# Mixing eight experts as one base expert plus seven weighted differences, with the expert biases carried in the last row of the weights

## The edit

With weights that sum to one, the mixture is the eighth expert's output plus the weighted differences of the other seven to it. The setup subtracts the eighth expert's weights from the other seven. TensorE multiplies a tile by three differences in one bank (384 columns) and four in the other (512), and, once a group, each tile by the eighth expert itself (128 columns, three products) into the bank where the biases' matmul went. VectorE weighs three, ScalarE four. Because normalised channels sum to zero, each weight's last row is subtracted from its other rows; the last input channel is then set to 1 and the last row of the weights holds the biases. The transposing, splitting and matmul of the weights for the biases go. The setup gets transfers for the rows (`wlast` spreads eight rows of 512 B over 127 partitions), a wait ahead of them in SyncE's order, and two more subtractions of 1024 elements on GpSimd.

```diff
-    HALF = E // 2
+    BASE = E - 1
+    DV, AV = BASE // 2, BASE - BASE // 2
...
-        ys = wk[:, 0:R * HALF * C].rearrange("p (r n) -> p r n", r=R)
+        ys = wk[:, 0:R * AV * C].rearrange("p (r n) -> p r n", r=R)
...
-        W_SCALE, W_HIGH, SPREAD_LOW, TURN_W, W_COPY, BIAS, START_SUM = 14, 12, 12, 8, 9, 3, 3
+        BASE_MM, START_SUM = 3, 3
...
-            sp.dma_start(eb_raw[0:96], bass.AP(tensor=expert_b.tensor, offset=0, ap=[[0, 3 * R], [C, E], [1, C]]))\
-              .then_inc(maxima_in, 16)
+            sp.dma_start(eb_raw[0:E], expert_b).then_inc(maxima_in, 16)
...
+            sp.wait_ge(abs_ready, 1)
+            sp.wait_ge(rows_zero, 1)
+            sp.dma_start(we_raw[C - 1:C].rearrange("p e c -> p (e c)"),
+                         bass.AP(tensor=expert_b.tensor, offset=0, ap=[[E * C, 1], [1, E * C]])).then_inc(rows_in, 16)
+            for p0, p1 in ((0, 112), (112, C - 1)):
+                sp.dma_start(wlast[p0:p1], bass.AP(tensor=expert_w.tensor, offset=(C - 1) * C,
+                                                   ap=[[0, p1 - p0], [C * C, E], [1, C]])).then_inc(rows_in, 16)
+            sp.dma_start(rwlast[:, :], bass.AP(tensor=router_w.tensor, offset=(C - 1) * E, ap=[[0, 128], [1, E]]))\
+              .then_inc(rows_in, 16)
...
+            g.memset(wlast[:, :, :], 0.0).then_inc(rows_zero, 1)
...
-            prepared(g.tensor_scalar(we_sc, we_raw, inv[:, EW:EW + 1], KSC, ALU.mult, ALU.mult))
+            prepared(g.tensor_tensor(we_sc, we_raw, wlast[:, :, :], ALU.subtract))
+            prepared(g.tensor_tensor(we_sc[:, 0:BASE], we_sc[:, 0:BASE],
+                                     we_sc[:, BASE].unsqueeze(1).broadcast_to([128, BASE, C]), ALU.subtract))
+            prepared(g.tensor_scalar(we_sc, we_sc, inv[:, EW:EW + 1], KSC, ALU.mult, ALU.mult))
             prepared(g.tensor_copy(weh[:, :, :], we_sc))
             prepared(g.tensor_tensor(wel[:, :, :], we_sc, weh[:, :, :], ALU.subtract))
-            prepared(g.tensor_scalar(rw_sc, rw_raw, inv[:, RW:RW + 1], KSC, ALU.mult, ALU.mult))
+            prepared(g.tensor_tensor(rw_sc, rw_raw, rwlast[:, :], ALU.subtract))
+            prepared(g.tensor_scalar(rw_sc, rw_sc, inv[:, RW:RW + 1], KSC, ALU.mult, ALU.mult))
             prepared(g.tensor_copy(rwh[:, :], rw_sc))
             prepared(g.tensor_tensor(rwl[:, :], rw_sc, rwh[:, :], ALU.subtract))
-
-            prepared(g.tensor_scalar(eb_sc[0:96], eb_raw[0:96], inv[0:96, EB:EB + 1], KSC, ALU.mult, ALU.mult))
-            prepared(g.tensor_copy(eb_hi[:, :], eb_sc[0:96]))
-            prepared(g.tensor_tensor(eb_sc[64:96], eb_sc[64:96], eb_hi[64:96], ALU.subtract))
-            for rows, src in ((slice(0, 64), eb_hi[0:64]), (slice(64, 96), eb_sc[64:96])):
-                n = rows.stop - rows.start
-                prepared(g.tensor_tensor(bblk[rows], src.unsqueeze(1).broadcast_to([n, R, C]),
-                                         bmask[rows].unsqueeze(2).broadcast_to([n, R, C]), ALU.mult))
             prepared(g.tensor_scalar(wf[:, :], w_raw, F0, None, ALU.mult))
...
-            def spread_low(n):
-                g.wait_ge(wh_ready, n + 1)
-                g.tensor_tensor(wcat[:, 1], wscl[:, :], wcat[:, 0], ALU.subtract).then_inc(wcat_ready, 1)
...
+            g.wait_ge(h_ready, CHUNKS - 1)
+            g.memset(xc[:, :, :, C - 1:C], 1.0).then_inc(ones_ready, 1)
...
-            def w_copy(n):
-                a.wait_ge(wT_done, n + 1)
-                wait_from_one(a, pb_done, n)
-                a.activation(wTs[:, :], PWT, ACT.Copy).then_inc(wTs_ready, 1)
...
                     wait_from_one(a, sum_b, ((n - 1) * R + r) // 2 + 1)
                 ins = a.activation(ys[:, r, e * C:(e + 1) * C], PY[2 * (r % 2) + 1][:, e * C:(e + 1) * C],
-                                   ACT.Copy, scale=wsel[:, n % TD, r, HALF + e:HALF + e + 1])
-                if e == HALF - 1:
+                                   ACT.Copy, scale=wsel[:, n % TD, r, DV + e:DV + e + 1])
+                if e == AV - 1:
                     ins.then_inc(act_part, 1)
...
-                    ins = a.activation(xc[:, n % 2, r], x1[:, n, r], ACT.Identity,
+                    ins = a.activation(xc[:, n % 2, r, 0:C - 1], x1[:, n, r, 0:C - 1], ACT.Identity,
...
-            def w_scale(n):
-
-                a.wait_ge(w_ready, n + 1)
-                wait_from_one(a, wcat_ready, n)
-                a.activation(wscl[:, :], wsel[:, n % TD].rearrange("p r e -> p (r e)"), ACT.Copy,
-                             scale=sc[:, KWE:KWE + 1]).then_inc(wscl_ready, 1)
-
-            def w_high(n):
-                a.wait_ge(wscl_ready, n + 1)
-                wait_from_one(a, wT_done, n)
-                a.activation(wcat[:, 0:3:2], wscl[:, :].unsqueeze(1).broadcast_to([128, 2, R * E]),
-                             ACT.Copy).then_inc(wh_ready, 1)
...
-                for e in range(HALF):
+                for e in range(AV):
...
-                    v.wait_ge(dve_part, (n * R + r) * HALF + e)
+                    v.wait_ge(dve_part, (n * R + r) * DV + e)
...
             def start_sum(n):
 
-                v.wait_ge(pb_done, n + 1)
+                v.wait_ge(base_done, n + 1)
                 if n >= OD:
 
                     v.wait_ge(out_sent[n % OD], 16 * (n // OD))
-                v.scalar_tensor_tensor(out=acc[:, n % OD], in0=PW, scalar=sc[:, SEB:SEB + 1], in1=x1[:, n],
+                v.scalar_tensor_tensor(out=acc[:, n % OD], in0=PW, scalar=sc[:, SBASE:SBASE + 1], in1=x1[:, n],
                                        op0=ALU.mult, op1=ALU.add).then_inc(acc_init, 1)
...
-                for e in range(HALF):
+                for e in range(DV):
...
+                if n < 2:
+                    p.wait_ge(ones_ready, 1)
...
-            def turn_w(n):
-                p.wait_ge(wcat_ready, n + 1)
-
-                p.wait_ge(lg_ready, issued(n, TURN_W, ROUTER))
-                wait_from_one(p, wTs_ready, n)
-                p.transpose(PWT, wcat[:, :, :].rearrange("p k e -> p (k e)"), ident[:, :]).then_inc(wT_done, 1)
-
-            def bias(n):
-                p.wait_ge(wTs_ready, n + 1)
-
-                projection_read(issued(n, BIAS, PROJECT))
+            def base(n):
+                p.wait_ge(xTl_ready, n + 1)
+
+                projection_read(issued(n, BASE_MM, PROJECT))
                 wait_from_one(p, acc_init, n)
-                p.matmul(PW, wTs[:, :], bblk[:, :, :], start=True, stop=True).then_inc(pb_done, 1)
-
-            wh = [weh[:, s * HALF:(s + 1) * HALF].rearrange("p e c -> p (e c)") for s in range(2)]
-            wl = [wel[:, s * HALF:(s + 1) * HALF].rearrange("p e c -> p (e c)") for s in range(2)]
+                for r in range(R):
+                    hi, lo = xTh[:, n % TD, r], xTl[:, n % TD, r]
+                    p.matmul(PW[:, r], hi, weh[:, BASE], start=True, stop=False)
+                    p.matmul(PW[:, r], hi, wel[:, BASE], start=False, stop=False)
+                    ins = p.matmul(PW[:, r], lo, weh[:, BASE], start=False, stop=True)
+                ins.then_inc(base_done, 1)
+
+            wh, wl = [[w[:, e0:e1].rearrange("p e c -> p (e c)") for e0, e1 in ((0, DV), (DV, BASE))]
+                      for w in (weh, wel)]
 
             def experts(n, r):
 
                 tile = n * R + r
                 if tile >= 2:
                     p.wait_ge(act_part, tile - 1)
-                    p.wait_ge(dve_part, (tile - 1) * HALF)
+                    p.wait_ge(dve_part, (tile - 1) * DV)
                 hi, lo = xTh[:, n % TD, r], xTl[:, n % TD, r]
                 for s in range(2):
-                    bank = PY[2 * (r % 2) + s]
+                    bank = PY[2 * (r % 2) + s][:, 0:(DV, AV)[s] * C]
...
```

More of the change, by code:

```diff
@@ L98, in metaformer_half_image @@
         xload = hsf[0:KP, 0:XB * nbuf].rearrange("p (s b c) -> p s b c", s=XB, b=LNB)
-        raw = sb("raw", [128, 2 * E * C + 8 * C + 2 * E], f32)
+        raw = sb("raw", [128, 2 * E * C + 7 * C + 2 * E], f32)
         rw = raw[:, :]
@@ L115, in metaformer_half_image @@
         eb_raw = part(C)
-        eb_sc = part(C)
         w_raw = part(C)
@@ L166, in metaformer_half_image @@
         brow = sb("brow", [128, C], bf16)
-        bblk = sb("bblk", [96, R, C], f16)
-        eb_hi = sb("eb_hi", [96, C], f16)
-        bmask = sb("bmask", [96, R], f32)
+        wlast = sb("wlast", [128, E, C], f32)
+        rwlast = sb("rwlast", [128, E], f32)
         rb4 = sb("rb4", [128, R, E], f32)
@@ L183, in metaformer_half_image @@
         sc = sb("sc", [128, 8], f32)
-        NSG, SBV, ISE, SR, SEB, KWE = range(6)
+        NSG, SBV, ISE, SR, SBASE = range(5)
         kraw = sb("kraw", [128, 4, KS, KS], f32)
@@ L221, in metaformer_half_image @@
         wsel = sb("wsel", [128, TD, R, E], f32)
-        wscl = sb("wscl", [128, R * E], f32)
-        wcat = sb("wcat", [128, 3, R * E], f16)
-        wTs = sb("wTs", [96, 128], f16)
         PS = pb("PS", [128, 8, 512], f32)
@@ L230, in metaformer_half_image @@
         PR = PM[:, 0:R * E]
```

(60 more changed lines are left out.)

## The computation

```python
# conv part: layer norm over channels, 7x7 circular convolutions, gates, scan, projection
x = x + _L0_conv_ref(_ln_c(x), ..., L0_conv_W_out, L0_conv_b_out, 8)
# mixture of experts, per pixel: 8 experts of 128x128, the best two are mixed
t = _to_tokens(x)
xn = _ln_t(t)                                   # (v - mean) / sqrt(var + 1e-5), over 128 channels
router_probs = softmax(xn @ router_w + router_b)
top_p, top_i = jax.lax.top_k(router_probs, 2)
top_p = top_p / jnp.sum(top_p, axis=-1, keepdims=True)
expert_out = jnp.einsum('bnd,edc->bnec', xn, expert_w) + expert_b
t = t + (top_p-weighted sum of the two chosen rows of expert_out)
```

## Where the time went without the edit

| what | before |
|---|---|
| time, median of 3 runs | 304.89 us (304.85 to 304.94) |
| span of the profiled execution, slowest core | 303.9 us (cores 299.4 to 303.9) |
| TensorE busy | 229.6 us, 76% |
| VectorE busy | 248.7 us, 82% |
| ScalarE busy | 231.6 us, 76% |
| GpSimd busy | 184.5 us, 61% |
| DMA | 27.31 MB, mean 90 GB/s |

### Its profile

One profiled execution on the slowest core, in us unless ns is written; L12 is line 12 of the kernel. 1 busy time (PEld: TensorE's weight loads), 2 busy tenths in 40 slices (PEclk: granted clock), 3 DMA queues, 4 the chain that ended last, 5 costly groups with the idle time before them and its releaser, 6 DMA issues.

```text
span 303.9 us, 9135 instructions; the slowest of 8 cores (299.4 to 303.9 us)
## 1 busy us (share of the span) xinstructions
PE 229.6 (76%) x2215; PEld 148.8 (49%) x2215; DVE 248.7 (82%) x982; ACT 231.6 (76%) x647; POOL 184.5 (61%) x392
## 2 busy tenths in 40 slices
PE   0004565587999999999778889978898787878771
PEld 0001222237999999747655545535554453333220
DVE  2859899981267998875889999998999999998875
ACT  2377889981499899975888898967898878876662
POOL 8832121449999881061235776767678768777773
PEclk9999958997999999999999999989999999999998
DMA  6982511640556653095000100001010100000011
GB/s 153 269 264 40 191 23 25 208 154 2 157 198 213 214 202 132 11 332 214 1 4 0 39 33 5 36 36 37 2 38 36 39 35 36 24 16 35 37 37 69
DMA packets 13458, 27.31 MB, mean 90 GB/s; under 512 B 4617, under 2 KB 6431, under 8 KB 13407
## 3 DMA queue, kind: packets, MB, share of 16 engines
q1 hardware_dynamic: 13407, 26.74, 27.2%
HBM read 21.81 MB, written 4.93 MB: 88 GB/s over the span
## 4 chain that ended last, share of the span: by engine, by line
DVE 34%; PE 29%; issue 24%; ACT 3%; DMA 3%; SPq 3%; DVEq 2%; POOL 0%; ACTq 0%; POOLq 0%
PE PS L1340 18%; DVE work L1248 16%; DVE stats L1036 4%; PE PS L1425 4%; DMA hs<-xb 3%; DVE stats L1177 2%; DVE mi L1220 2%; PE PS L1374 1%; DVE mx L1208 1%; PE PS L1415 1%; DVE XN L1171 1%; ACT hs L773 1%; ACT work L912 1%; DVE mv L1189 1%; SPq L451 1%
## 5 line engine op out<-in xcount | busy, mean ns | idle before, releaser
L894 ACT ACTIVATE work<-PS,wsel 128x128 f32<-128x128 f32 x256 | 81.5, 369 | 17.4 <-PE PS L1417 16.0
L1248 DVE SCALAR_TENSOR_TENSOR work<-PS,wsel,work 128x128 f32<-128x128 f32 x256 | 84.3, 342 | 10.8 <-PE PS L1417 2.9
L1415 PE MATMUL PS<-weh,XN 128*128 128x512 f16 x128 | 48.8, 381 | 22.2 <-DVE work L1248 21.9
L1340 PE MATMUL PS<-toep,XN 128*128 128x48 f16 (+1 forms) x1152 | 55.5, 214 | 1.6 <-DVE XN L1085 1.6
L1340 PEld LDWEIGHTS PS<-toep,XN 128*128 128x128 f16 x1152 | 55.4, 102 | 1.9 <-issue 1.9
L1416 PE MATMUL PS<-wel,XN 128*128 128x512 f16 x128 | 48.8, 381 | 0.0
L1417 PE MATMUL PS<-weh,XN 128*128 128x512 f16 x128 | 48.7, 380 | 0.0
L680 POOL TENSOR_TENSOR work<-work 128x512 f32<-128x512 f32 x31 | 39.3, 1268 | 3.4 <-ACT work L894 2.7
L1415 PEld LDWEIGHTS PS<-weh,XN 128*128 128x128 f16 x128 | 12.4, 97 | 42.7 <-issue 35.1
L1305 PE MATMUL PS<-XN,perm 128*128 128x512 f16 x40 | 18.3, 458 | 13.6 <-DVE XN L1080 6.0
L912 ACT ACTIVATE work<-XN,nmr,rstd 128x128 f32<-128x128 f32 x64 | 28.0, 504 | 0.0
(11 more groups left out here) (163 smaller groups left out, 566.4 us busy)
## 6 DMA issues: line engine op xcount, KB each, us to landing
toep<-tap_table SPq DMA_DIRECT2D x64, 169.8 KB
hs<-xb SPq DMA_DIRECT2D x10, 512.0 KB, 7.1
XN<-xt SPq DMA_DIRECT2D x8, 512.0 KB, 8.9
y<-work SPq DMA_DIRECT2D x15, 256.0 KB, 2.0
raw<-expert_w SPq DMA_DIRECT2D x1, 512.0 KB
tap_table<-toep SPq DMA_DIRECT2D x2, 238.0 KB, 5.1
hs<-xb SPq DMA_DIRECT2D x1, 320.0 KB, 3.6
tap_table<-work SPq DMA_DIRECT2D x16, 14.9 KB, 1.9
```

The lines of the kernel that those rows point to most:

```text
L894: ins = a.activation(ys[:, r, e * C:(e + 1) * C], PY[2 * (r % 2) + 1][:, e * C:(e + 1) * C], ACT.Copy, scale=wsel[:, n % TD, r, HALF + e:H ...
L1248: v.scalar_tensor_tensor(out=acc[:, n % OD, r], in0=PY[2 * (r % 2)][:, e * C:(e + 1) * C], scalar=wsel[:, n % TD, r, e:e + 1], in1=acc[:, ...
L1340: ins = p.matmul(into[:, :, :, lo:hi], XN[:, c, xl, s * WB:s * WB + NBLK], taps[:, :, :, u:u + hi - lo, wl], start=t == 0, stop=t == len(t ...
L1415: p.matmul(bank, hi, wh[s], start=True, stop=False)
```

## Measured

Change in run time: -4.6%.

The kernel after takes 291.67 us as median, the kernel before beside it 304.91 us; the ratio is 0.954 (95% interval 0.949 to 0.960). One of the four runs of the kernel after took 304.48 us, with the cores of one die at a granted clock of 0.83 to 0.89; it is not in the ratio, and the other three lie between 291.40 and 291.83 us.

The account below looks back on a forecast made before the run. The prediction took VectorE to set the mixture's pace: 304.9 us, less 17.6 for 16 shorter groups, plus 2 for transfers, gave 289.3 us. It forecast 289.5 us, with a range of 285 to 296 us.

Parts of the forecast that it names:

- VectorE as what bounds the stage: Mixture stage: VectorE sets the pace, busy for 19.20 of 20 us from 230 to 250 us, hardly waiting for TensorE.
- 1.1 us less a group, 17.6 us in all: Mixture stage: each of 16 groups gets 1.1 us shorter by four fewer VectorE weighings, 17.6 us together.
- other engines come close behind and keep 0.27 us of a group's 1.37: Mixture stage: with ScalarE and TensorE close behind VectorE, a group gets 1.1 us less rather than 1.37.
- The biases' chain as no gain of its own: Mixture stage: ScalarE's three small copies, a transpose and the biases' matmul go each group; no separate gain was counted.
- 2 us for the transfers ahead of the image loads: First stage: new transfers, over 0.5 MB in 512 B pieces, go ahead of SyncE's image loads; charged 2 us.
- Nothing for GpSimd's longer setup: Setup: GpSimd's added work was charged nothing, as lying beside the convolutions.
- The clock as the way to a slower kernel: Mixture stage: TensorE's low clock in a third of the groups makes about 311 us; any slowdown over 0.2% had chance 0.05.

## Review

### Why the prediction was right in its time, and where a step of it missed

The main cause: VectorE set the pace of the mixture, and the change takes 64 of its 256 weighings. With the fourth weighing of each tile alone put back into the kernel after, it took 310.2 us (one run) instead of 291.67: 18.5 us for the 64 instructions.

- **VectorE as what bounds the stage: right.** Before, it was busy for 19.20 of 20 us, and TensorE waited for it. The put-back weighing brought both back: VectorE 19.19, TensorE 17.12 of 20 us.
- **1.1 us less a group, 17.6 us in all: right in its number, partly by luck.** First to last opening of a sum went from 134.3 to 117.9 us over 15 groups, 1.09 us a group; with 1.3 us at the end that is 17.7 us. But the sum began from 1.37 us a group, four times the listed 342 ns, and on VectorE the next instruction starts 0.26 us behind the start of a weighing. Between the kernel with the weighing put back and the kernel after, VectorE's busy time fell by 16.0 us over 15 groups (slowest core), 1.07 us a group, and the groups by 1.13 us each. VectorE's own work had little more to give.
- **That other engines come close behind and keep 0.27 us of a group's 1.37: true of the engines, mostly wrong as the reason.** TensorE is busy for 48.9 of 50 us from 180 to 230 us after, like VectorE. But with a third of the matmuls of the seven differences taken away the 15 groups became only 1.3 us shorter, 0.09 us a group, and the kernel 2.1 us. Where the other engines count is the next step: another 64 weighings taken away gave 6.8 us only, and then TensorE was busy for 19.97 of 20 us.
- **The biases' chain as no gain of its own: right.** Taken from the kernel before, where VectorE has four weighings, it left 304.74 us against 305.12 us, ratio 0.9986 (0.9967 to 1.0006).
- **2 us for the transfers ahead of the image loads: about right, a little high.** Moved behind the loads, with the wait ahead of them, they gave 1.8 us back (289.83 us), and the first convolution matmul went from 70.8 to 69.5 us, where it was before. In the mean of the cores the two kernels differ there by 1.3 us.
- **Nothing for GpSimd's longer setup, as it "lies beside the convolutions": wrong, by 3.1 us.** Beside them in time, it holds up VectorE, which is on their path: while a subtraction of 2.38 us ran on GpSimd, VectorE's clamp of the gates took 2.32 us instead of 0.43, and beside the next one, of 2.09 us, its softplus took 2.97 instead of 1.15. From the first convolution matmul to the first residual sum the kernel took 70.4 us against 67.3. Without the two subtractions it took 66.7, and the time was 288.46 us, 3.2 less. The rows for this were in the trace before: a softplus of 3.04 us at 97 us, as GpSimd split the weights (rows below the list). The Trainium skill has the rule, in SBUF — State Buffer, "Who interferes with whom": a VectorE instruction with two inputs in SBUF, or in a two-port mode, and a GpSimd one that reads SBUF cannot run at once, and whichever comes second waits for the whole of the other. This case's trace agrees, with the durations above, and the other way round: an addition of GpSimd that began at 94.12 us, beside a softplus that began at 93.95, took 1.12 us where others took 0.26 to 0.29.
- **The clock as the way to a slower kernel: did not come.** The clock slices after are no lower in the mixture than before, and TensorE's busier stream was granted 1.00 from 165 to 270 us, where the kernel before had 0.89 from 195 to 210 us.

The rows of the kernel before, GpSimd and then VectorE:

```profile
97.19 2.15 POOL L599 TENSOR_TENSOR wel<-raw,weh 128x1024 f16<-128x1024 f32 x1 [0.15 <-POOL weh L598]
```

```profile
93.68 1.17 DVE L1145 SCALAR_TENSOR_TENSOR hs<-work 128x512 f32<-128x512 f32 x1
...
97.24 3.04 DVE L1145 SCALAR_TENSOR_TENSOR hs<-work 128x512 f32<-128x512 f32 x1
```

The time was 2.2 us above the 289.5 forecast and 2.4 above the 289.3 to which its terms add up: -17.7 instead of -17.6 for the mixture, +1.3 instead of +2 for the loads in the mean of the cores, and +3.1 instead of 0 for the setup. The 0.1 us of the mixture is luck: the discount for other engines stood in for an overlap inside VectorE that was not reckoned with.

### What to carry to other kernels

Price a removed instruction by the engine that paces the stage, and there by the time from its start to the start of the next (0.26 us here) rather than by its listed duration (0.34 us). Then look how full the next engine is: the first 64 weighings here were worth 18.5 us, the next 64, of the same length, 6.8 us. Setup put on an idle GpSimd is free only where VectorE is not on the path; before calling it free, look in the timeline for VectorE instructions that take several times their median while GpSimd is busy. One-off transfers belong behind the loads that the first stage waits for, if their data are needed later: here that was worth 1.8 us.

### What was not expected of the hardware

- How much of GpSimd's time passes over to VectorE: without two instructions of 2.38 and 2.09 us the kernel was 3.2 us shorter.
- That a weighing on VectorE takes less of its time than is listed: the next instruction starts 0.26 us behind its start, at a listed duration of 0.34 us.
- Small matmuls in a row come cheaply. The eighth expert's, of 128 columns with a weight load each, follow each other at 0.05 to 0.06 us at full clock, though each is listed at 0.22 us; those of 512 columns at 0.21 to 0.22, listed at 0.38 (kernel after, timeline of TensorE):

```profile
182.06 0.38 PE L1390 MATMUL PS<-weh,XN 128*128 128x512 f16 x1
182.28 0.38 PE L1391 MATMUL PS<-wel,XN 128*128 128x512 f16 x1
...
183.15 0.22 PE L1373 MATMUL PS<-weh,XN 128*128 128x128 f16 x1
183.20 0.22 PE L1374 MATMUL PS<-wel,XN 128*128 128x128 f16 x1
183.26 0.22 PE L1375 MATMUL PS<-weh,XN 128*128 128x128 f16 x1
```

So the swap of 128 columns of a tile's matmul for a matmul of 128 columns is nearly even in TensorE's time, and the next ones overlap three quarters of the listed duration of a short one. The profile models the ends of matmuls, so that only the starts are measured. The Trainium skill, in TensorE: Matmul & The Clock Gate, "Single matmul latency", gives (398 + columns) / 2.4 ns for a single bf16 matmul at the warm clock, 219 ns at 128 columns and 379 at 512; the listed 0.22 and 0.38 us are the same, but as modelled ends they do not test it.
